# Feed-forward: the down projection dealt out behind the first three chunks of gate and up, with two buffers for the turned intermediate

### Which function is being tuned?

```python
h = jax.nn.silu(bit_linear(x, w_gate)) * bit_linear(x, w_up)   # 512 -> 2048
h = rms_norm(h, ln_weight)
return bit_linear(h, w_down)                                   # 2048 -> 512
...
def bit_linear(x, w):       # forward value
    return jnp.einsum('bsh,oh->bso', activation_quant(x), weight_quant(w))
...
x = x + jnp.tanh(g_xattn[0]) * _L0_xattn_ref(_layernorm(x, axis=-1), ctx_2048, ...)
x = x + jnp.tanh(g_ffn[0]) * _L0_ffn_ref(_layernorm(x, axis=-1), ...)
```

### What was edited?

hT gets a second buffer, used by even and odd tiles in turn, with a semaphore for each. The turn of a tile waits for the down projection two tiles back, where it waited for the one just before; the integer conversion waits for the turn of two tiles back. The down projection of tile t-2 is cut into 5, 5 and 6 matmuls, which follow chunks 0, 1 and 2 of gate and up of tile t; its first piece waits for hT and for the free bank. The order of the other engines' work is as it was.

```diff
@@ -949,7 +949,7 @@
         z = sh.r["k"][:, 0, :].bitcast(F32).rearrange("p (b n) -> p b n", b=2)
         junk = sb("junk", [P, 2, CH], BF16)
         hq = sh.r["q"][:, 0, 0:2 * I].bitcast(BF16).rearrange("p (b n) -> p b n", b=2)
-        hT = sb("hT", [P, KI, P], BF16)
+        hT = sb("hT", [P, 2, KI, P], BF16)
         ident = sb("identb", [P, P], BF16)
         cst = sb("cst", [P, 3], F32)
         xdq = sb("xdq", [P, 2, 2], F32)
@@ -970,7 +970,8 @@
         xT_in = [sem(f"xT_in{slot}") for slot in range(2)]
         g_done, u_done, silu_done, h_done, sq_done, z_done = (sem(n) for n in ("g_done", "u_done", "silu_done", "h_done", "sq_done", "z_done"))
         hs_done = {n: sem(f"h_{n}") for n in ("max", "sum", "veps", "rstd", "allmax", "clip", "inv", "scale", "dq", "round", "int")}
-        hT_in, y_done, y_out, stored = (sem(n) for n in ("hT_in", "fy_done", "fy_out", "stored"))
+        y_done, y_out, stored = (sem(n) for n in ("fy_done", "fy_out", "stored"))
+        hT_in = [sem(f"hT_in{slot}") for slot in range(2)]
         block = ctx.enter_context(nc.Block())
 
         NROW = [KI, KI, KD]
@@ -1006,6 +1007,10 @@
 
             return 8 * t + (16 if i == 0 else 8)
 
+        def h_landed(t, i):
+
+            return 16 * t + (32 if i == 0 else 16)
+
         def weight_dst(j, g):
 
             if j < 2:
@@ -1036,10 +1041,10 @@
                 sp.dma_start_transpose(xT[:, i, :, :], xq[:, i, :]).then_inc(xT_in[i], 16)
 
             def turn_h(t, i):
-                wait(sp, y_done, t)
+                wait(sp, y_done, t - 1)
                 for half in range(2):
                     wait(sp, hs_done["int"], 2 * t + half + 1)
-                    sp.dma_start_transpose(hT[:, half * 8:half * 8 + 8, :], hq[:, i, half * I // 2:(half + 1) * I // 2]).then_inc(hT_in, 16)
+                    sp.dma_start_transpose(hT[:, i, half * 8:half * 8 + 8, :], hq[:, i, half * I // 2:(half + 1) * I // 2]).then_inc(hT_in[i], 16)
 
             turn_x(0, 0)
             for t in range(TILES + 2):
@@ -1140,7 +1145,8 @@
 
             def hidden_int(t, i):
                 wait(act, hs_done["round"], t + 1)
-                wait(act, hT_in, 32 * (t - 1))
+                if not isinstance(t, int) or t >= 2:
+                    wait(act, hT_in[i], h_landed(t - 2, i))
                 for half in range(2):
                     cols = slice(half * I // 2, (half + 1) * I // 2)
                     nc.scalar.activation(hq[:, i, cols], z[:, i, cols], ACT.Copy, bias=-MAGIC).then_inc(hs_done["int"], 1)
@@ -1362,25 +1368,25 @@
                         last = nc.tensor.matmul(bank[c % 2][:, :], xT[:, i, k, :], w[:, k, c * CH:(c + 1) * CH], start=(k == 0), stop=(k == KD - 1))
                     last.then_inc(done, 1)
 
-            def down(t):
-                wait(pe, y_out, t)
-                wait(pe, hT_in, 32 * (t + 1))
-                for k in range(KI):
-                    last = nc.tensor.matmul(Yp[:, :], hT[:, k, :], wdT[:, k, :], start=(k == 0), stop=(k == KI - 1))
-                last.then_inc(y_done, 1)
+            def down(t, i, ks):
+                if ks[0] == 0:
+                    wait(pe, y_out, t)
+                    wait(pe, hT_in[i], h_landed(t, i))
+                for k in ks:
+                    last = nc.tensor.matmul(Yp[:, :], hT[:, i, k, :], wdT[:, k, :], start=(k == 0), stop=(k == KI - 1))
+                if ks[-1] == KI - 1:
+                    last.then_inc(y_done, 1)
 
             pe.wait_ge(wturned_dve, 3 * GROUP // 2)
             pe.wait_ge(wturned_act, 3 * GROUP // 2)
 
             def step(t, i, has=(1, 1, 1, 1, 1)):
                 _, x1_, now, last, last2 = has
-                if now:
-                    gate_up(t, i, 0)
-                if now:
-                    gate_up(t, i, 1)
-                    gate_up(t, i, 2)
-                if last2:
-                    down(t - 2)
+                for c, ks in enumerate((range(5), range(5, 10), range(10, KI))):
+                    if now:
+                        gate_up(t, i, c)
+                    if last2:
+                        down(t - 2, i, ks)
                 if now:
                     gate_up(t, i, 3)
 
```

### What did one profiled run look like?

How to read it: one execution, slowest core, us unless ns; L and a number is a source line. 1 busy time by engine, 2 the same in 40 slices (tenths; PEclk the granted TensorE clock), 3 DMA queues, 4 the chain that set the end, 5 groups by cost and what they waited for, 6 DMA issues and landing times. The chain is left out here.

```text
span 2270.2 us, 40830 instructions
## 1 busy us (share of the span) xinstructions
PE 2056.9 (91%) x13984; PEld 1359.8 (60%) x14016; DVE 1531.3 (67%) x3905; ACT 1010.2 (44%) x2300; POOL 348.3 (15%) x404
## 2 busy tenths in 40 slices
PE   1389999999999999999999999999998728999997
PEld 0257777677767777776777677767775524333332
DVE  3577667666666666666667666666665557888884
ACT  4543333333333333333333333333333656777775
POOL 0000000000000000000000000000000106777774
PEclk9699999999999999999999999999999969999998
DMA  8332333333343333333333333333335932444443
GB/s 281 117 93 59 77 62 75 62 75 71 70 85 70 66 71 67 70 71 67 80 59 78 67 71 80 73 74 67 60 61 147 254 119 49 102 102 101 102 104 79
DMA packets 473160, 200.76 MB, mean 88 GB/s; under 512 B 433936, under 2 KB 433936, under 8 KB 471824
## 3 DMA queue, kind: packets, MB, share of 16 engines
q1 hardware_dynamic: 468656, 177.31, 35.5%
q0 software_dynamic: 4320, 20.97, 2.7%
HBM read 76.55 MB, written 16.78 MB: 41 GB/s over the span
## 5 line engine op out<-in xcount | busy, mean ns | idle before, releaser
L480 ACT ACTIVATE QK<-ps 128x512 f16<-128x512 f32 x256 | 152.8, 597 | 1010.5 <-PE ps L819 1010.5
L830 PE MATMUL ps<-w_v,xcT 128*128 128x512 f16 x1536 | 378.0, 384 | 70.1 <-DVE w_v L631 46.2
L819 PE MATMUL ps<-xcT,w_q 128*128 128x256 f16 x3072 | 378.9, 273 | 30.4 <-DVE w_q L631 20.0
L819 PE MATMUL ps<-xcT,w_k 128*128 128x256 f16 x3072 | 378.3, 273 | 0.0
L865 PE MATMUL ps<-w_o,OT 128*128 128x512 f16 x1536 | 376.7, 382 | 0.0
L819 PEld LDWEIGHTS ps<-xcT,w_q 128*128 128x128 f16 x3072 | 300.8, 98 | 122.1 <-DVE w_q L631 20.4
L819 PEld LDWEIGHTS ps<-xcT,w_k 128*128 128x128 f16 x3072 | 301.2, 98 | 35.4
L717 DVE SCALAR_TENSOR_TENSOR QK<-ps,QK 128x512 f16<-128x512 f32 x256 | 176.7, 690 | 202.7 <-ACT QK L480 202.7
L488 ACT ACTIVATE Pf<-ps,nb_,bscl 128x256 f32<-128x256 f32 x512 | 283.0, 560 | 41.4 <-DVE nb_ L697 41.4
L830 PEld LDWEIGHTS ps<-w_v,xcT 128*128 128x128 f16 x1536 | 149.9, 99 | 208.4 <-issue 67.7
L865 PEld LDWEIGHTS ps<-w_o,OT 128*128 128x128 f16 x1536 | 151.3, 99 | 181.0 <-issue 3.9
(11 more groups left out here) (127 smaller groups left out, 1926.6 us busy)
## 6 DMA issues: line engine op xcount, KB each, us to landing
xraw<-in_x_dram SPq DMA_DIRECT2D x16, 512.0 KB, 4.0
craw<-in_ctx_dram SPq DMA_DIRECT2D x16, 512.0 KB, 3.6
VO<-in_L_xattn_Wo_dram SPq DMA_DIRECT2D x8, 1024.0 KB, 6.4
resid<-in_x_dram SPq DMA_DIRECT2D x16, 512.0 KB, 4.0
PT<-Ps SPq DMA_TRANSPOSE x512, 2.5
x<-resid SPq DMA_DIRECT2D x16, 512.0 KB, 3.0
out_dram<-x1t SPq DMA_DIRECT2D x32, 256.0 KB, 2.4
x1t<-x SPq DMA_DIRECT2D x26, 256.0 KB, 2.8
```

What stands on the lines that cost most here:

```text
L819: done = nc.tensor.matmul(QKp[i % 2][:, side * S:(side + 1) * S], w[:, pw, kt, i * P:(i + 1) * P], xcT[:, par, side, pm, kt, :], start=(kt ...
L830: done = nc.tensor.matmul(bank[:, :], xcT[:, par, 1, pm, kt, t * P:(t + 1) * P], w_view["v"][:, pw, kt, group * 512:(group + 1) * 512], st ...
```

### How long did it take before?

| | before |
|---|---|
| time, median of 3 runs | 2273.51 us (2271.77 to 2277.76) |
| profiled execution: time, span | 2272.28 us, 2270.2 us |
| first and last start of a down projection (L1369) | 1908.0, 2266.6 us |
| TensorE busy in 2000 to 2100 us | 95.49 us, granted clock 1.00 |
| VectorE, ScalarE, GpSimd busy there | 82.54, 75.97, 72.89 us |
| TensorE waiting for hT, 1896 us to the end | 21.1 us in 32 waits |

### Faster or slower?

Change in run time: +7.0%.

The changed kernel takes 2438.36 us (median of 6 runs, 2428.07 to 2439.71) against 2273.36 us for the kernel before, measured beside it: ratio 1.0704, 95% interval 1.0688 to 1.0721. It is slower, as forecast, but by 165 us where 96 us were forecast, and outside the range given.

A forecast was written before the change was run, and what follows sets the result against it. A loop through hT was taken to bound each steady tile: 8.6 us to silu of chunk 3 plus 6.2 us makes 14.8 us, 3.3 us more, 96 us over some 29 tiles. Forecast 2369 us, between 2350 and 2390; slower 0.94.

The forecast's parts named there:

- the second buffer removes no wait that counts: Turn of hT: held by the conversion behind silu of chunk 3; old down projection ended over 3 us before the first turn.
- a loop through hT, the down projection and the gate of chunk 3 sets the 11.50 us: Steady feed-forward before: down projection, gate and silu of chunk 3, conversions, turns and landing set the 11.50 us period.
- the moved matmuls stand behind the wait for hT, inside a loop of 14.8 us: Steady tile after: 16 gate and up matmuls (3.6 us) join the loop; period 8.6 + 6.2 = 14.8 us.
- forecast at 5.0 us after the landing: ScalarE in a steady tile after: silu of chunk 2 at about 5.0 us, then rounding (2.10 us) and a square.
- forecast at 8.6 us: ScalarE in a steady tile after: silu of chunk 3 at about 8.6 us, behind silu of chunk 2, rounding and a square.
- the matmuls behind the landing take as long as in the kernel before: TensorE from hT's landing to the end of gate of chunk 3: 36 matmuls, 8.2 us, instead of 16 + 4.
- the stall would be about 3.9 us: TensorE waiting for hT in a steady tile: stall grows to about 3.9 us a tile, from 0.28 to 0.39 us.
- The other side: If hT were there when chunk 0 ends, stalls of about 0.35 us a tile vanish: about 2263 us; faster 0.03.

### Why was the prediction right in direction and wrong in size?

The main cause: the first use of the turned intermediate was moved ahead of 16 gate and up matmuls that had covered its way through conversion, turn and landing. The way from one landing of the turned intermediate to the next then sets the period: 14.36 us a tile where it was 11.50, even with the clock kept whole. And in the stall of about 3.8 us a tile that comes with it, TensorE's clock falls to half, which lengthens the same way again, to 17.06 us. With the down projection put back whole behind chunk 2, both buffers kept, the kernel took 2268.9 us, against 2438.36 us as changed and 2271.56 us before.

- **That the second buffer removes no wait that counts: right in the steady tiles.** With it, and the down projection in the old place, a tile still took about 11.5 us with 0.25 to 0.40 us of waiting for hT. The turn was held by the integer conversion behind the silu of chunk 3, not by the buffer. In the kernel before, only the last tile's turn waited for the down projection ahead of it.
- **That in the kernel before a loop through hT, the down projection and the gate of chunk 3 sets the 11.50 us: not so by its trace.** The silu of chunk 3 there (2062.01 us) did not wait for that gate. It stood behind the rounding and a square on ScalarE, which had no gap between them, and the rounding had waited 2.77 us for VectorE's scale of the rows. Followed back from there, as the lines below show, the period closes over VectorE and GpSimd alone. The sum did not need this step, since the new loop was added up by itself.
- **That the moved matmuls stand behind the wait for hT, inside a loop of 14.8 us: the mechanism was right, and the size nearly so.** With the stall filled by 14 matmuls whose result is not used, so that the clock stays whole, the period was 14.36 us and the kernel took 2358.08 us, 86.5 us above before, where 96 us had been forecast. The silu of chunk 2, forecast at 5.0 us after the landing, came at 4.96 us there, and that of chunk 3, forecast at 8.6 us, at 8.14 us: silu, rounding and square follow each other a little faster on ScalarE than their single durations add up to.
- **That the matmuls behind the landing take as long as in the kernel before, so that 36 of them take 8.2 us and the silu of chunk 2 comes after about 5.0 us: this step failed.** It kept the granted clock of the kernel before, 1.00, for a kernel with a stall about ten times as long. In the trace after, the first thirteen matmuls behind the stall run at 0.50 and take 5.52 us, where thirteen at full clock take 2.81; the silu of chunk 2 comes 7.72 us after the landing (2082.08 to 2089.80), and that of chunk 3 10.90 us after it (2082.08 to 2092.98). The missing term is the clock's 17.06 - 14.36 = 2.70 us a tile, and in all 2438.36 - 2358.08 = 80 us; less the 11 us by which the rest of the sum was too long (2369 against 2358), that is the 69 us between 2369 and 2438. The trace before had the sign of it, in its last two down projections, shown below: behind stalls of 5.44 and 4.58 us they take 5.42 and 5.30 us where 3.63 is usual.
- **That the stall would be about 3.9 us: right, at 3.78 us.** The stall hardly depends on the clock here, as far as the order of the work tells: the slow matmuls are ahead of the conversion in the loop, and the matmuls that run while hT is under way are at full clock again. So a correct stall could be forecast with a wrong period; the number to check was what the clock does behind it.
- **The other side, that hT might be there in time and the time be 2263 us: its price was close by luck.** With the pieces in place, and the down projection reading its own weights in place of hT and not waiting for it, the kernel took 2259.65 us, but a steady tile still took 11.50 us, with 0.97 us of waiting for VectorE to free the bank of the down projection. The whole gain lay outside the steady tiles, so the 0.35 us of waiting for hT per tile was no gain to be had there.

The lines of the kernel before on two of these points, first the way by which its period closes (timeline, 2048 to 2073 us; L1069, L1091 and L1084 are GpSimd's, L1243 and L1270 VectorE's):

```profile
2048.28 0.19 POOL L1069 TENSOR_TENSOR xst<-xst,cst 128x1 f32<-128x1 f32 x1 [1.18 <-DVE xst L1204]
...
2050.43 0.69 DVE L1243 TENSOR_REDUCE hst<-w_k 128x1 f32<-128x512 f32 x1 [0.44 <-POOL w_k L1091]
...
2053.22 1.27 POOL L1091 TENSOR_TENSOR w_k<-hf,lnw 128x512 f32<-128x512 f32 x1 [1.60 <-DVE hf L1238]
...
2056.80 1.26 POOL L1091 TENSOR_TENSOR w_k<-hf,lnw 128x512 f32<-128x512 f32 x1
...
2058.03 0.57 POOL L1084 TENSOR_TENSOR hst<-hst,cst 128x1 f32<-128x1 f32 x1
...
2059.15 0.21 DVE L1270 TENSOR_SCALAR hst<-hst 128x1 f32<-128x1 f32 x1
...
2059.78 0.19 POOL L1069 TENSOR_TENSOR xst<-xst,cst 128x1 f32<-128x1 f32 x1 [1.18 <-DVE xst L1204]
```

GpSimd and VectorE wait for each other in turn; from each of these lines to the next their work goes on without a gap worth naming, and by the profile none of it waits for TensorE. After 11.50 us (2048.28 to 2059.78) the same instruction waits the same 1.18 us. With the wait for hT left out, the three waits of 1.18, 0.44 and 1.60 us are there unchanged, and so is the period. That this loop sets the 11.50 us is a reading of two traces; no run made these two engines faster.

Then the last two down projections of the kernel before (timeline, PE):

```profile
2251.63 5.42 PE L1369 MATMUL fps<-VO,hT 128*128 128x512 bf16 x16 [5.44 <-DMA hT<-w_q]
2261.63 5.30 PE L1369 MATMUL fps<-VO,hT 128*128 128x512 bf16 x16 [4.58 <-DMA hT<-w_q]
```

The granted clock over these two is 0.66 and 0.68.

The Trainium skill, "TensorE: Matmul & The Clock Gate", section "HAM oscillation — how this bites in real kernels", describes a matmul kernel that waits for a DMA in each pass of its loop, drops to half clock in the wait and starts each pass cold. The trace after agrees: granted clock 0.50 behind the stall of 3.78 us in its steady tiles, and 0.99 to 1.00 ahead of the next. The Trainium skill, "TensorE: Matmul & The Clock Gate", section "Wait — 56ns, not 53.3ns?", states 426.7 ns from start to start for 512 columns at half clock and 215.7 ns at full; here 13 matmuls in 5.52 us are 425 ns each, and 13 in 2.81 us are 216 ns.

### What carries over to other kernels?

Before work is spread more evenly over an engine, follow each input of the moved work back to what releases it: if that release lies behind the same engine's later work, moving the first use forward adds everything between to a loop, and a second buffer does not help when the producer, not the buffer, is last. When a forecast contains a new TensorE stall of microseconds, look for a stall of like length in the traces at hand, at the ends of a pipeline too, and read the granted clock behind it; the matmuls after the stall may be twice as long and be in the loop. And a short wait that recurs in every tile does not yet show that its chain sets the period: follow the chain back until it closes, as here it closed over two other engines.

### What did the runs show of the hardware that was not expected?

- The clock falls within a loop of a single tile: behind a stall of 3.78 us, thirteen matmuls of 512 columns at a granted clock of 0.50; in steady tiles, behind stalls of 1.89, 0.81 and 0.28 to 0.39 us, 1.00.
- It was no different behind a stall of another cause: with the wait for hT left out, the last down projection waited 3.27 us for VectorE, and its sixteen matmuls took 5.31 us at 0.68. Nor does the length alone tell: with the down projection in two pieces, eight matmuls behind a stall of 2.00 us took 1.89 us, and behind the next, of 2.01 us, 2.77 us.
- Added matmuls whose result nobody reads made the kernel faster, 2358.08 us against 2438.36 us, with no other change: TensorE's busy time in 2000 to 2100 us rose from 77.05 to 94.65 us and the granted clock from 0.81 to 1.00.
- The wait that TensorE shows need not be what sets its pace: it waited 0.28 to 0.39 us a tile for hT before, and 0.97 us a tile for the bank of the down projection when it no longer waited for hT, at the same 11.50 us a tile.
